# A two-layer image tower with routed experts: an earlier and shorter second batch of sorted rows, two expert tiles loaded and turned ahead of the last ranks, four output buffers

## The chip, the cores and the metric

The kernel runs on one core of one Trainium2 chip. The metric is the device time of one execution in microseconds (us). Engines are named as the profile names them: PE is TensorE (PEld its weight loads), DVE VectorE, ACT ScalarE, POOL GpSimd, SP the engine that here only issues transfers. Each engine works through its own queue in the order in which the program puts it there and waits at semaphores, so an instruction that waits also holds everything queued behind it on its engine.

## The reference, cut to what matters

```python
h = tok(x)                                  # 64 images x 36 positions, 128 features
h = h + attention0(layernorm(h))            # first layer
h = h + ffn0(layernorm(h))
h = h + attention1(layernorm(h))            # 2 highway layers, gated attention per image
# last layer (L1_ffn): attention, layernorm, then one expert of 8 per token
o = softmax(q @ k.T / 4) @ v @ Wo + bo
t = layernorm(x + o) * g + b                # 2304 tokens
probs = softmax(t @ gate_W + gate_b)        # 8 experts
idx, gw = argmax(probs), max(probs)
hid = gelu(t @ W1[idx] + b1[idx])           # 128 -> 512
out = gw * (hid @ W2[idx] + b2[idx])        # 512 -> 128
h = h + out
```

All data are float32. Each token needs only its own expert, so the kernel sorts the tokens by expert in DRAM and multiplies them in tiles of 128 rows that have one expert each.

## The kernel before, in words

The first block (tokens, first attention) is untouched. The second block treats the 2304 tokens in 22 groups of 108 (three images each), numbered 0 to 21. `pipeline` (L106) unrolls a software pipeline: in step s a stage with lag k handles group s - k; an engine runs the stages of one step in the order of its list, then those of the next step. Steps 10 to 15 are a hardware loop, the others are written out.

Routing is done in three batches of groups, bounded by `FIRST_END, SECOND_END = 10, 18`. For each batch DVE picks the winning expert per token (`tops`, `winners`, `totals`; L1219 to L1246), PE counts ranks with small bf16 products (`rank_batch`, L145 to L158), DVE turns ranks into row numbers (`put`, `settle_rows`; L1251 to L1260, which raise the semaphore `slots_done1`), and POOL sends each group's rows to their sorted places in DRAM with one indirect transfer per group (`send_row`, L902). When the second batch's counts are known, DVE lists those expert tiles that are sure to be full (`list_early`, `place_early`): `EARLY` = 8 of the 25 tiles. The other 17 wait for the last batch (`list_late`).

POOL also does three small things of every group in that pipeline: `root`, the inverse square root of a layernorm (L871, L874), which `nb` and `x` on DVE (L1372) wait for; `keys` (L892), which makes `kb`, the masked keys that the attention scores on PE (L1054) wait for; and `add_bo` (L898). `keys` is the first stage of a POOL step, with lag 5: group 21's is in step 26.

The chain of one group in the last layer is: `kb` (POOL) -> scores L1054 (PE) -> `less` L1484 (DVE) -> `ex` L1101 (ACT) -> turned L974 (PE) -> `pT` (ACT) -> L1029, the weighted values (PE) -> `on` (DVE) -> projection L1063 (PE) -> `y` L1478 (DVE) -> root (POOL) -> `nb` L1372 (DVE) -> turned L992 (PE) -> gate logits L1020 (PE) -> `lg_all` L1419 (DVE).

The expert block (`block2`) follows on each engine. SP loads a tile's normed rows `nt` (L1581) and later its other columns `rest` (L1585); PE turns `nt` (L1596), ACT applies gain and bias, DVE copies the expert's first weights `first_w` (L1665; those of tiles 0 and 1 earlier, L1647), PE multiplies (L1603), ACT applies the gelu (L1635), PE multiplies again (L1618), DVE adds the bias (`ye`, L1670), writes the destinations (`to`, L1676) and the scaled sum (`res`, L1681), and POOL sends the rows to the output with an indirect transfer (L1549). Every buffer there is a pair: `to` of tile t waits until the transfer of tile t - 2 has landed.

Of the kernel before, what the change touches and what calls it, by code (L numbers as in the profile page):

```python
# [29 lines left out]
P = 128  # L30
# [18 lines left out]
FIRST_END, SECOND_END = 10, 18  # L49
# [23 lines left out]
ExpertParts = namedtuple("ExpertParts", "sync gpsimd tensor scalar vector fetch_first")  # L73
# [16 lines left out]
class Tile:  # L90


    def __init__(self, u, c, lag, tiles):
        self.n = 2 * u + (c - lag)
        self.par = (c - lag) % 2
        self.half = u + (c - lag) // 2
        self.live = not isinstance(u, int) or 0 <= self.n < tiles
# [8 lines left out]
def pipeline(eng, stages, tiles, loop_from, loop_to):  # L106
# [4 lines left out]
    def step(u, c):  # L111
        for stage, lag in stages:
            t = Tile(u, c, lag, tiles)
            if t.live:
                stage(t)

    for i in range(2 * loop_from):
        step(i // 2, i % 2)
    with eng.Fori(loop_from, loop_to) as u:
        step(u, 0)  # L120
        step(u, 1)
    for i in range(2 * loop_to, last):
        step(i // 2, i % 2)
# [593 lines left out]
def block1(nc, ctx, sem, banks, V, col, row, Wident, w_head_mask, sent, h_all, xb_all, n_all, lg_all, hs_dram, stored,  # L717
# [104 lines left out]
    def _(sp):  # L822
# [15 lines left out]

        def keep_xb(t):
# [6 lines left out]
        def clear(t):  # L846
# [12 lines left out]
    def _(pool):  # L859
# [60 lines left out]
        def send_second(t):  # L920
            if not isinstance(t.n, int) or t.n <= SECOND_END or t.n > SECOND_END + 2:
                return
            if t.n == SECOND_END + 1:
# [3 lines left out]
                for g in range(3):  # L927
                    send_row(FIRST_END + g)
            else:
                for g in range(2):  # L930
                    send_row(FIRST_END + 3 + g)
# [6 lines left out]
        for g in range(FIRST_END + 5, SECOND_END):  # L938
            send_row(g)
# [8 lines left out]
    def _(pe):  # L948
# [137 lines left out]
        pe.wait_ge(s["hot_ready1"], 7)  # L1086
        rank_batch(nc, U0[0:G, 0:LAST_BATCH * EXPERTS], route, 2, SECOND_END, GROUPS).then_inc(s["ranks_done1"], 1)
        pe.wait_ge(s["hot_ready1"], 8)
        count_batches(nc, U0[0:G, LAST_BATCH * EXPERTS:(LAST_BATCH + 1) * EXPERTS], route, 3).then_inc(s["ranks_done1"], 1)
        experts.tensor(pe)  # L1090

    @block.scalar
    def _(act):
# [68 lines left out]
        def values(t):  # L1162
# [18 lines left out]
        act.wait_ge(s["less_found1"], 3)  # L1181
        nc.scalar.activation(route["expo"][:, SECOND_END:GROUPS, :], route["less"][:, SECOND_END:GROUPS, :], ACT.Exp)\
          .then_inc(s["expo_done1"], 1)
        act.wait_ge(s["expo_done1"], 3)
# [590 lines left out]
```

## Time and profile before

| | |
|---|---|
| three runs | 475.49, 476.17, 476.18 us; median 476.17 |
| the profiled execution | 473.86 us, of which the span on the core is 472.0 |
| busy share of the span | PE 83%, PEld 67%, ACT 65%, DVE 61%, POOL 41% |
| mean granted clock of TensorE | 0.901 of full |

The profiled execution spends 1.86 us outside the span that the trace covers. Three stretches of the trace concern the change. Up to about 400.9 us the last groups of the pipeline are worked off. Between 400.9 and 413 us the routing ends and the experts begin. From 413 us to 462 us PE multiplies expert tiles, and the rest is the last outputs' way to DRAM.

### The profile page before, as it was taken

To read this page: it belongs to the slowest core of one execution; us is meant where nothing else is said; L and a number is where in the kernel's file an instruction comes from. 1 tells how busy PE (TensorE), PEld (TensorE's weight loads), DVE (VectorE), ACT (ScalarE), POOL (GpSimd) and SP (SyncE) were. 2 spreads that over 40 slices of the span, in tenths; PEclk is the share of its full clock that TensorE was granted. 3 is DMA by queue.
4 is the path that set the end of the run, shared out by engine and by line. 5 is a ranking of instruction groups with operands and counts; after the bars stand their busy time and mean duration, and the time that the engine had idled before them with its cause. 6 is when DMAs were issued, how large, how long until landed. Compare 5 with 4: busy or idle time off the path is not lost.

```text
span 472.0 us, 12110 instructions
## 1 busy us (share of the span) xinstructions
PE 392.4 (83%) x3008; PEld 314.1 (67%) x3009; DVE 287.3 (61%) x1057; ACT 307.3 (65%) x1018; POOL 195.4 (41%) x378
## 2 busy tenths in 40 slices
PE   4859899999965148889999999999989984599991
PEld 4636667666644036667888788788777763589990
DVE  1435556657665434468877878878767666465551
ACT  1437577677754024488898889888868872467770
POOL 1424333343321122334454454454466647434442
PEclk9979899999995555699999999999989997599996
DMA  5566666556442099353354345330011112333330
GB/s 191 167 178 169 207 171 192 175 165 191 137 113 66 22 343 400 108 183 112 125 190 151 116 155 188 117 127 11 11 38 36 43 40 67 94 82 95 94 86 29
DMA packets 46732, 61.22 MB, mean 130 GB/s; under 512 B 23144, under 2 KB 39356, under 8 KB 45664
## 3 DMA queue, kind: packets, MB, share of 16 engines
q1 hardware_dynamic: 41392, 47.98, 32.6%
q10 hardware_dynamic: 2592, 7.08, 4.7%
q0 software_dynamic: 2704, 5.65, 3.9%
q8 instruction: 18, 0.29, 0.3%
q14 instruction: 26, 0.21, 0.2%
HBM read 43.70 MB, written 34.54 MB: 166 GB/s over the span
## 4 chain that ended last, share of the span: by engine, by line
PE 38%; issue 6%; ACT 6%; DVE 5%; POOL 4%; DMA 4%; DVEq 1%; SPq 0%; POOLq 0%; ACTq 0%
PE bank L1029 5%; PE bank L1603 5%; PE bank L1618 4%; PE bank L1072 3%; PE bank L974 2%; PE bank L992 2%; DMA sent<-hs_dram 2%; PE bank L957 2%; PE bank L983 2%; PE bank L984 2%; PE bank L958 2%; ACT pT L1126 2%; PE bank L1040 1%; PE bank L1054 1%; POOL sorted_dram L902 1%
## 5 line engine op out<-in xcount | busy, mean ns | idle before, releaser
L532 ACT ACTIVATE ex<-s,less 128x64 f32<-128x64 f32 x144 | 36.3, 336 | 18.8 <-DVE less L696 18.8
L1101 ACT ACTIVATE ex<-bank,less 108x108 f32<-108x108 f32 x176 | 44.5, 361 | 0.8 <-DVE less L1484 0.8
L874 POOL TENSOR_TENSOR rstd<-ve,pow_col 108x1 f32<-108x1 f32 x66 | 39.5, 598 | 5.2
L426 PE MATMUL bank<-w,patch 128*128 128x128 f32 x216 | 30.9, 297 | 8.6 <-DMA patch<-patches 6.3
L1635 ACT ACTIVATE hT<-bank,first_w 128x128 f32<-128x128 f32 x100 | 28.6, 369 | 14.4 <-PE bank L1603 14.4
L1029 PE MATMUL bank<-v,pT 108*108 108x68 f32 x352 | 37.3, 259 | 0.7 <-ACT pT L1126 0.7
L1549 POOL DMA_INDIRECT out<-res,to x25 | 24.0, 959 | 32.7 <-DVE res L1681 32.4
L690 DVE TENSOR_TENSOR s<-bank,bs 128x512 f32<-128x512 f32 x18 | 12.5, 692 | 39.5 <-DMA bs<-bd_dram 39.5
L1029 PEld LDWEIGHTS bank<-v,pT 108*108 108x108 f32 x352 | 35.1, 175 | 1.3 <-ACT pT L1126 0.9
L871 POOL TENSOR_TENSOR ve<-mv,eps_ 108x1 f32<-108x1 f32 x66 | 13.1, 199 | 51.5 <-DVE mv L1365 51.4
L426 PEld LDWEIGHTS bank<-w,patch 128*128 128x128 f32 x216 | 27.7, 205 | 9.4 <-DMA w<-weights 5.5
L892 POOL TENSOR_TENSOR kb<-kS,in_half 128x432 f32<-128x432 f32 x22 | 20.0, 907 | 30.4 <-ACT kS L1120 30.4
L1603 PE MATMUL bank<-t2T,first_w 128*128 128x128 f32 x200 | 29.1, 291 | 0.7 <-ACT t2T L1628 0.7
L1110 ACT ACTIVATE relu<-bank,cols 128x108 f32<-128x108 f32 x44 | 15.5, 351 | 21.2 <-PE bank L958 20.9
L902 POOL DMA_INDIRECT sorted_dram<-sent,slot x22 | 22.6, 1025 | 14.4 <-issue 8.9
L1618 PE MATMUL bank<-W_sb,hT 128*128 x200 | 28.0, 284 | 0.4 <-ACT hT L1635 0.4
L1386 DVE SCALAR_TENSOR_TENSOR mixb<-gate,mix 128x108 f32<-128x108 f32 x44 | 13.3, 303 | 23.9 <-POOL mix L882 17.2
L1603 PEld LDWEIGHTS bank<-t2T,first_w 128*128 128x128 f32 x200 | 26.0, 203 | 2.4 <-issue 1.1
L593 POOL TENSOR_TENSOR ve<-mv,eps 128x1 f32<-128x1 f32 x18 | 3.4, 192 | 56.4 <-DVE mv L710 56.4
L1618 PEld LDWEIGHTS bank<-W_sb,hT 128*128 128x128 f32 x200 | 25.1, 197 | 0.8 <-issue 0.6
L525 ACT ACTIVATE bd<-bank 128x1016 f32<-128x1016 f32 x18 | 18.3, 1016 | 11.1 <-PE bank L497 11.1
L992 PEld LDWEIGHTS bank<-w,x 108*128 108x128 f32 x44 | 7.5, 171 | 26.3 <-issue 20.5
(228 smaller groups left out, 1185.1 us busy)
## 6 DMA issues: line engine op xcount, KB each, us to landing
sorted_dram<-empty SPq DMA_DIRECT2D x16, 1217.4 KB, 6.1
bd_dram<-bd SPq DMA_DIRECT2D x18, 508.0 KB, 3.0
patch<-patches ACTq DMA_DIRECT2D x18, 384.0 KB, 3.6
bs<-bd_dram SPq DMA_DIRECT2D x36, 128.0 KB, 3.3
W_sb<-W SPq DMA_DIRECT2D x1, 2064.0 KB, 12.2
W_sb<-W SPq DMA_DIRECT2D x1, 2048.0 KB, 13.6
rest<-sorted_dram SPq DMA_DIRECT2D x25, 65.0 KB, 1.9
nt<-sorted_dram SPq DMA_DIRECT2D x25, 64.0 KB
```

Of the source, the lines that this page charges most:

```text
L426: mm = nc.tensor.matmul(AT["embed"][:, 0:P], patch[t.par][:, c * P:(c + 1) * P], W("tok", c * P, (c + 1) * P), start=(c == 0), stop=(c == ...
L525: nc.scalar.activation(bd[t.par][:, :].rearrange("p (b n) -> p b n", b=2), BD[:, :, 0:4 * REL], ACT.Identity).then_inc(bd_copied, 1)
L532: e = nc.scalar.activation(ex[t.par][:, h * IMAGES:(h + 1) * IMAGES], s1[t.par][:, h, :], ACT.Exp, bias=less[t.par][:, h:h + 1])
L874: nc.gpsimd.tensor_tensor(rstd[t.par][:, :], ve[t.par][:, :], pow_col[0:G, :], ALU.pow)\
L892: nc.gpsimd.tensor_tensor(kb[t.par][:, :, :], over(kS[t.par][:, :], 1, HALF, [P, HALF, G]), over(in_half1[:, :], 2, G, [P, HALF, G]), ALU. ...
L902: pool.indirect_dma_start(out=sorted_dram, out_offset=bass.IndirectOffsetOnAxis(ap=route["slot"][0:rows, g:g + 1], axis=0), in_=sent[0:row ...
L1029: mm = nc.tensor.matmul(T[0:G, b, at:at + FOUR], pT[t.par][:, h, :], v17[t.par][:, b * HALF:(b + 1) * HALF, :].rearrange("p h d -> p (h d) ...
L1101: e = nc.scalar.activation(ex[t.par][:, h, :], S[0:G, h // HALF, (h % HALF) * G:(h % HALF + 1) * G], ACT.Exp, bias=less[t.par][:, h:h + 1])
L1549: pool.indirect_dma_start(out=out, out_offset=bass.IndirectOffsetOnAxis(ap=to[t.par][:, 0:1], axis=0), in_=res[t.par][:, :], in_offset=Non ...
L1603: mm = nc.tensor.matmul(HT[t.par][:, c * P:(c + 1) * P], first_w[t.par][:, c * P:(c + 1) * P], tT[t.par][:, :], start=True, stop=True)
L1618: mm = nc.tensor.matmul(YB[t.par][:, 0:P], hT[t.par][:, c * P:(c + 1) * P], W2_sb[:, bass.ds(e * FF + c * P, P)], start=(c == 0), stop=(c ...
L1635: g = nc.scalar.activation(hT[t.par][:, c * P:(c + 1) * P], HT[t.par][:, c * P:(c + 1) * P], ACT.Gelu_apprx_tanh, bias=first_w[t.par][:, F ...
```

## The change: what it does

There are four edits.

1. `SECOND_END` is 17 instead of 18, so the second batch has groups 10 to 16 and the last batch 17 to 21. The picks, ranks and row numbers of the second batch come one pipeline step earlier. `EARLY` follows and is 7. The lists of sure tiles (`list_early`, `place_early`) stay in the steps where they were.
2. POOL's `send_second` runs from group 17's step on, at the end of the step in which the row numbers are made: groups 10 to 12, then 13 to 15, then 16. Before, they were sent as three and two, from two steps later in POOL's queue on, and three after the pipeline.
3. SP issues the loads of expert tiles 0 and 1 inside the pipeline (`load_first`), ahead of its last `keep` transfer. On PE the ranks and counts of the last batch stand behind the turning of tiles 0 and 1 and the first product of tile 0; on ACT the last exponentials and the table change for the gelu stand behind the gains of tiles 0 and 1.
4. `rest`, `to` and `res` have four buffers each instead of two, with the loops of SP, DVE and POOL over four tiles per turn. PE's and ACT's loops keep two.

```diff
-FIRST_END, SECOND_END = 10, 18
+FIRST_END, SECOND_END = 10, 17
...
+        def load_experts(t):
+            if isinstance(t.n, int) and t.n == GROUPS - 1:
+                experts.load_first(sp)
...
-            (clear, 0), (keep_xb, 2), (keep, 5)],
+            (clear, 0), (keep_xb, 2), (load_experts, 5), (keep, 5)],
             GROUPS, LOOP[0], CLEARS // 2)
-        for q in kept:
-            sp.wait_ge(q, 16 * GROUPS // 2)
...
         def send_second(t):
-            if not isinstance(t.n, int) or t.n <= SECOND_END or t.n > SECOND_END + 2:
+            if not isinstance(t.n, int) or t.n < SECOND_END or t.n > SECOND_END + 2:
                 return
-            if t.n == SECOND_END + 1:
+            if t.n == SECOND_END:
                 pool.wait_ge(s["slots_done1"], 2)
...
+            first = FIRST_END + 3 * (t.n - SECOND_END)
+            for g in range(first, min(first + 3, SECOND_END)):
+                send_row(g)
...
-        for g in range(FIRST_END + 5, SECOND_END):
-            send_row(g)
...
-        pe.wait_ge(s["hot_ready1"], 7)
-        rank_batch(nc, U0[0:G, 0:LAST_BATCH * EXPERTS], route, 2, SECOND_END, GROUPS).then_inc(s["ranks_done1"], 1)
...
+        def rank_last(t):
...
-            if not isinstance(t.n, int) or t.n != SECOND_END + 1:
+            if not isinstance(t.n, int) or t.n != GROUPS - 3:
...
-    rest = pair("rest", [P, ROW - P])
-    to = pair("to", [P, 1], I32)
-    res = pair("res", [P, P])
+    rest = four("rest", [P, ROW - P])
+    to = four("to", [P, 1], I32)
+    res = four("res", [P, P])
...
+    def load_first(sp):
+
+        sp.wait_ge(tiles_listed, 1)
+        sp.wait_ge(sorted_in, 16 * SECOND_END)
+        for i in range(2):
...
+            sp.dma_start(nt[i][:, :], in_tiles[bass.ds(at, 1), :, 0:P].rearrange("t p e -> (t p) e")).then_inc(nt_in[i], 16)
...
         def load_rest(t):
-            reused(sp, "res_done", t)
...
+            after(sp, s["res_done"], t.n - 3)
...
-        pipeline(pe, [(turn_n, 1), (hidden, 2), (read_expert, 3), (expert_out, 3)], SLOT_TILES, *LOOP)
+        pipeline(pe, [(turn_n, 1), (hidden, 2), (rank_last, 2), (read_expert, 3), (expert_out, 3)], SLOT_TILES, *LOOP)
...
-        pipeline(act, [(gain, 1), (gelu, 2)], SLOT_TILES, *LOOP)
+        pipeline(act, [(gain, 1), (weigh_last, 2), (gelu, 2)], SLOT_TILES, *LOOP)
...
         def destinations(t):
-            dve.wait_ge(rest_in[t.par], 16 * (t.half + 1))
-            after(dve, out_done[t.par], 16 * t.half)
...
+            dve.wait_ge(rest_in[t.ring], 16 * (t.round + 1))
+            after(dve, out_done[t.ring], 16 * t.round)
```

What stands in a row on POOL from group 20's `xb` on, in the kernel before (`kb` is L892, the only one left is group 21's; the first L902 is group 9's):

```order
L898 TENSOR_TENSOR xb<-x,bias_rows 108x128
L902 DMA sorted_dram<-sent,slot 19328x258
L892 TENSOR_TENSOR kb<-kS,in_half 128x432
L871 TENSOR_TENSOR ve<-mv,eps_ 108x1
L874 TENSOR_TENSOR rstd<-ve,pow_col 108x1
L898 TENSOR_TENSOR xb<-x,bias_rows 108x128
L871 TENSOR_TENSOR ve<-mv,eps_ 108x1
L874 TENSOR_TENSOR rstd<-ve,pow_col 108x1
L902 DMA sorted_dram<-sent,slot 19328x258 x3
L871 TENSOR_TENSOR ve<-mv,eps_ 108x1
L874 TENSOR_TENSOR rstd<-ve,pow_col 108x1
L902 DMA sorted_dram<-sent,slot 19328x258 x2
```

And in the changed kernel, where the same lines carry numbers higher by five:

```order
L903 TENSOR_TENSOR xb<-x,bias_rows 108x128
L907 DMA sorted_dram<-sent,slot 19328x258 x4
L897 TENSOR_TENSOR kb<-kS,in_half 128x432
L876 TENSOR_TENSOR ve<-mv,eps_ 108x1
L879 TENSOR_TENSOR rstd<-ve,pow_col 108x1
L903 TENSOR_TENSOR xb<-x,bias_rows 108x128
L907 DMA sorted_dram<-sent,slot 19328x258 x3
L876 TENSOR_TENSOR ve<-mv,eps_ 108x1
L879 TENSOR_TENSOR rstd<-ve,pow_col 108x1
L907 DMA sorted_dram<-sent,slot 19328x258
L876 TENSOR_TENSOR ve<-mv,eps_ 108x1
L879 TENSOR_TENSOR rstd<-ve,pow_col 108x1
```

Three sends of the second batch, the first of which waits for the row numbers, moved from behind group 21's `kb` and two roots to ahead of them.

On PE, from the last gate logits on (L1020), before:

```order
L1020 MATMUL bank<-w,tT 108x8
L145 MATMUL bank<-hotb,before_b 108x32
L147 MATMUL bank<-hot_sum_b,ones_b 108x32 x2
L150 MATMUL bank<-hotb,ones_b 108x24
L150 MATMUL bank<-hotb,ones_b 108x16
L150 MATMUL bank<-hotb,ones_b 108x8
L152 MATMUL bank<-base_b,ones_b 108x32
L158 MATMUL bank<-hot_sum_b,ones_b 108x8 x3
L1596 MATMUL bank<-w,nt 128x128 x2
L1603 MATMUL bank<-t2T,first_w 128x128 x4
```

And now:

```order
L1021 MATMUL bank<-w,tT 108x8
L1618 MATMUL bank<-w,nt 128x128 x2
L1625 MATMUL bank<-t2T,first_w 128x128 x4
L148 MATMUL bank<-hotb,before_b 108x40
L150 MATMUL bank<-hot_sum_b,ones_b 108x40 x2
L153 MATMUL bank<-hotb,ones_b 108x32
L153 MATMUL bank<-hotb,ones_b 108x24
L153 MATMUL bank<-hotb,ones_b 108x16
L153 MATMUL bank<-hotb,ones_b 108x8
L155 MATMUL bank<-base_b,ones_b 108x40
L161 MATMUL bank<-hot_sum_b,ones_b 108x8 x3
L1618 MATMUL bank<-w,nt 128x128
```

The two turns and the first product stand ahead of the ranks, which have one matmul more.

## Rows read from the trace of the kernel before

**Rows 1.** Timeline, PE, first tile's turn: start us, us, what, [idle before <-releaser]

```profile
406.61 0.45 PE L1596 MATMUL bank<-w,nt 128*128 128x128 f32 x1 [2.97 <-DMA nt<-sorted_dram]
```

**Rows 2.** Timeline, POOL and DVE, 381 to 396

```profile
381.62 0.91 POOL L892 TENSOR_TENSOR kb<-kS,in_half 128x432 f32<-128x432 f32 x1 [0.77 <-ACT kS L1120]
...
390.45 1.06 POOL L902 DMA_INDIRECT sorted_dram<-sent,slot  x1 [2.84 <-DVE slot L1260]
...
393.09 0.98 POOL L902 DMA_INDIRECT sorted_dram<-sent,slot  x1 [0.30 <-issue]
...
395.15 0.35 DVE L1372 TENSOR_SCALAR nb<-y,mv,rstd 108x128 f32<-108x128 f32 x1 [0.58 <-POOL rstd L874]
```

**Rows 3.** Timeline, POOL and PE, the first batch's first send

```profile
341.85 1.13 POOL L902 DMA_INDIRECT sorted_dram<-sent,slot  x1 [4.42 <-issue]
...
344.39 0.31 PE L992 MATMUL bank<-w,x 108*128 108x108 f32 x1 [1.45 <-DVE x L1372]
```

**Rows 4.** Timeline, PE and DVE, the second batch's picks and row numbers

```profile
379.28 0.42 DVE L1372 TENSOR_SCALAR x<-sent,mv,rstd 108x128 f32<-108x128 f32 x1 [0.65 <-POOL rstd L874]
...
381.07 1.65 PE L1029 MATMUL bank<-v,pT 108*108 108x68 f32 x16
...
383.40 0.22 DVE L1219 TENSOR_REDUCE top<-lg_all 108x8 f32<-108x64 f32 x1
...
386.15 1.65 PE L1029 MATMUL bank<-v,pT 108*108 108x68 f32 x16
...
388.66 0.23 DVE L1251 TENSOR_TENSOR slot_h<-bank,hotb 108x64 f32<-108x64 f32 x1 [0.29 <-PE bank L1020]
```

**Rows 5.** Timeline, the last group's chain and its gate logits

```profile
385.17 0.35 DVE L1372 TENSOR_SCALAR nb<-y,mv,rstd 108x128 f32<-108x128 f32 x1
...
386.63 1.06 DVE L1484 TENSOR_REDUCE less<-bank 108x8 f32<-108x864 f32 x1
...
400.36 0.53 PE L1020 MATMUL bank<-w,tT 128*108 128x8 f32 x2 [0.53 <-ACT tT L1120]
```

**Rows 6.** Windows of 1 us: busy of PE, PEld, DVE, ACT, POOL, PEclk, DMA, GB/s

```profile
344.00:345.00 1.00, 0.61 (x3) 0.49 (x3) 0.83 (x4) 0.26 (x1) 0.79 (x3) 0.85 0.05 14
...
396.00:397.00 1.00, 0.53 (x2) 0.43 (x2) 0.86 (x5) 0.41 (x1) 0.69 (x2) 0.50 0.22 66
```

**Rows 7.** Timeline, PE and DVE, from the last ranks to the third tile

```profile
402.56 0.27 PE L145 MATMUL bank<-hotb,before_b 108*108 108x32 bf16 x1 [1.67 <-DVE hotb L1237]
...
403.68 0.19 DVE L1251 TENSOR_TENSOR slot_h<-bank,hotb 108x32 f32<-108x32 f32 x1 [0.74 <-PE bank L158]
...
407.85 1.92 PE L1603 MATMUL bank<-t2T,first_w 128*128 128x128 f32 x8
...
411.10 0.43 DVE L1665 COPY first_w<-W_sb 128x516 f32 x1 [2.59 <-ACT hT L1635]
...
413.19 1.06 PE L1603 MATMUL bank<-t2T,first_w 128*128 128x128 f32 x8
...
413.41 0.29 DVE L1670 TENSOR_TENSOR ye<-bank,b_sb 128x128 f32<-128x128 f32 x1 [1.88 <-PE bank L1618]
```

**Rows 8.** Timeline, the last three tiles

```profile
457.69 1.06 PE L1618 MATMUL bank<-W_sb,hT 128*128 x8
...
460.50 0.96 POOL L1549 DMA_INDIRECT out<-res,to  x1 [0.80 <-DVE res L1681]
...
460.96 1.15 PE L1618 MATMUL bank<-W_sb,hT 128*128 x8 [0.43 <-ACT hT L1635]
...
463.03 0.15 DVE L1676 CAST to<-rest 128x1 int32<-128x1 f32 x1 [2.06 <-DMA out<-res,to]
...
465.52 0.95 POOL L1549 DMA_INDIRECT out<-res,to  x1 [0.30 <-issue]
```

**Rows 9.** Groups by line, 418 to 456: count, busy, mean ns, idle before <-releasers

```profile
L1603 PEld LDWEIGHTS bank<-t2T,first_w 128*128 128x128 f32 x152 | 18.4, 191 | 1.5 <-issue 1.1
...
L1676 DVE CAST to<-rest 128x1 int32<-128x1 f32 x19 | 2.9, 154 | 6.9 <-issue 3.7 <-DMA out<-res,to 3.2
```

More of the change, by code:

```diff
@@ L90, with __init__ @@
 class Tile:
-    def __init__(self, u, c, lag, tiles):
-        self.n = 2 * u + (c - lag)
+    def __init__(self, u, c, lag, tiles, steps=2):
+        self.n = steps * u + (c - lag)
         self.par = (c - lag) % 2
-        self.half = u + (c - lag) // 2
+        self.half = steps // 2 * u + (c - lag) // 2
+        if steps == 4:
+            self.ring = (c - lag) % 4
+            self.round = u + (c - lag) // 4
         self.live = not isinstance(u, int) or 0 <= self.n < tiles
@@ L103, in after, with pipeline @@
         eng.wait_ge(sem, count)
-def pipeline(eng, stages, tiles, loop_from, loop_to):
+def pipeline(eng, stages, tiles, loop_from, loop_to, steps=2):
     last = tiles + max(lag for _, lag in stages)
@@ L112, in step @@
         for stage, lag in stages:
-            t = Tile(u, c, lag, tiles)
+            t = Tile(u, c, lag, tiles, steps)
             if t.live:
                 stage(t)
-    for i in range(2 * loop_from):
-        step(i // 2, i % 2)
+    for i in range(steps * loop_from):
+        step(i // steps, i % steps)
     with eng.Fori(loop_from, loop_to) as u:
[L120 to L123, printed above, removed]
+        for c in range(steps):
+            step(u, c)
+    for i in range(steps * loop_to, last):
+        step(i // steps, i % steps)
 def last_read(eng, users_of, user, t, tiles):
@@ L1180, in _, with weigh_last @@
             GROUPS, *LOOP)
[L1181 to L1184, printed above, removed]
-        nc.scalar.activation(route["table_warm"][:, :], route["expo"][:, SECOND_END, 0:1], ACT.Gelu_apprx_tanh)
-        experts.scalar(act)
+        def weigh_last(t):
+            if not isinstance(t.n, int) or t.n != 0:
+                return
+            act.wait_ge(s["less_found1"], 3)
+            nc.scalar.activation(route["expo"][:, SECOND_END:GROUPS, :], route["less"][:, SECOND_END:GROUPS, :], ACT.Exp)\
+              .then_inc(s["expo_done1"], 1)
+            act.wait_ge(s["expo_done1"], 3)
+            nc.scalar.activation(route["table_warm"][:, :], route["expo"][:, SECOND_END, 0:1], ACT.Gelu_apprx_tanh)
+        experts.scalar(act, weigh_last)
     @block.vector
@@ L1516, in pair, with four @@
         return [sb(f"{name}{i}", shape, dt) for i in range(2)]
+    def four(name, shape, dt=F32):
+        return [sb(f"{name}{i}", shape, dt) for i in range(4)]
     NT, YB = [banks[4][:, p, :] for p in range(2)], banks[2:4]
```

63 lines of the change are left out of this document (32 added, 31 removed).

## The prediction

> **What bounds the kernel now.** I read the chain of waits first. Up to about 412 us it runs through the chain of the pipeline's groups, then through the last sends, and from there through PE's expert products to the last output transfers. The timelines of the three stretches show why. In the first, PE ends the last gate logits at 400.36 + 0.53 = 400.89 [rows 5]; I call that moment L. In the second, PE has nothing but the last ranks and waits 2.97 us for the first tile's rows, which start to be turned at 406.61 [rows 1]; the first product starts at 407.85 and runs at half clock [rows 7]. In the third PE is the bound: from 418 to 456 its weight loads for the first product stood still for 1.5 us in all, 1.1 of it for nothing that the profile shows [rows 9]. At the end DVE waits 2.06 us for an output buffer [rows 8]. The reader is to see that any gain must come between L and the third tile, or after the last product, and that whatever delays L is paid in full, as PE has no other work there.
>
> **Part A, the earlier second batch: what POOL now holds back.** DVE's picks take 385.17 - 383.40 = 1.77 us [rows 4, 5]. They move one step ahead, to just before a step in which DVE idled 0.65 us, so `x` of group 21 and all behind it come 1.77 - 0.65 = 1.1 late [rows 4]. Group 19's weighted values then run at 381.07 + 1.1 = 382.2. Ranks and `slot_h` follow such a start by 388.66 - 386.15 = 2.51, so at 384.7; the first send follows `slot_h` by 390.45 - 388.66 = 1.79, so at 386.5 [rows 2, 4]. Three sends take from 390.45 to 393.09 + 0.98 = 394.07, that is 3.62, so until 390.1 [rows 2]. Only then comes `kb` of group 21, which ran at 381.62 before, and ends 0.91 later at 391.0 [rows 2]. Queued behind it are group 18's root and group 21's `xb`. After its sends POOL needs 395.15 - 394.07 = 1.08 until `nb` starts on DVE [rows 2], so `nb` of group 18 starts at 392.1 instead of 385.17 [rows 5]: 6.9 late. `less` of group 21 waits behind it on DVE, and for the scores, which need `kb`; it is 6.9 late too. Who waits for POOL here is thus the whole last group.
>
> The same thing has happened once in this trace: POOL waited for the first batch's row numbers, its send came at 341.85 after 4.42 us idle, and PE stood 1.45 us for `x`, which hung on POOL's root behind that send [rows 3]. There `kb` was not behind it.
>
> Between `less` and L two things change. The root of group 20 is no longer behind three sends, so the 0.58 that DVE waited for it goes: -0.6 [rows 2]. And PE stands idle for some 5 us, from about 386 to 391. After its 1.45 us idle the clock fell to 0.85 within the next window; in the sparse stretch around 396 it was 0.50, that is 1.2 GHz [rows 3, 6]. So I expect half clock behind the 5 us. Eight weight chunks take 1.92 at half and 1.06 at full clock, 1.8 times as long [rows 7]; group 20's weighted values (1.65 [rows 4]) then take 1.3 more, of which I take 1.0, since ACT's exponentials lie beside a part. The bounds are 0 (the clock holds) and 3.4 (1.65 twice and some 0.95 of turning, all at 1.8 times).
>
> Sum for L: 6.9 - 0.6 + 1.0 = +7.3. Bounds: without DVE's 1.1, and with the lists that DVE makes in those steps lying wholly beside the chain (up to 1.5), +3.7 without a clock term; +9.7 with the largest.
>
> **Part B, two tiles ahead of the last ranks.** After `kb` POOL has four sends of 1.2 and two roots left, so all its rows are under way by about 400, and DVE lists the tiles ahead of L. The loads of tiles 0 and 1 then land ahead of L as well, and the 2.97 us go. The first tile's turn to its product is 407.85 - 406.61 = 1.24 [rows 1, 7]: the product starts at L + 1.3 and ends, still at half clock, at L + 3.2. The ranks, with `slot_h` behind them, take 403.68 - 402.56 = 1.12 [rows 7]: `slot_h` at L + 4.35. Before it was at 403.68, L + 2.8. So DVE's late work is later by 1.6 after L, while PE's product is earlier by 5.7. What is late next is DVE. From `slot_h` to the end of the second part of the late list it worked 411.10 - 2.59 - 403.68 = 4.83 us [rows 7]: until L + 9.2, and `first_w` of tile 2 follows at L + 9.4. Before, it was at 411.10, L + 10.2: a gain of only 0.8. Then `ye` of tile 0 no longer waits 1.88 for PE [rows 7], as PE has done that product at about L + 8.2; this gives 1.8. From tile 5 on PE is the bound again. Part B gives -2.6 against L. Left without cover by this: PE waits about 2 us for tile 2's weights.
>
> Tile 7 is the first that needs the last batch, one more group and one tile sooner. Five sends at 3.62 / 3 = 1.2 or a little more start by L + 4.35 + 1.79 = L + 6.1, the last at about L + 11.2. Tile 7's turn is due at about L + 18. The 7 us between hold a landing and a load, for which PE's wait was 2.97 before [rows 1]. I cost it at nothing; if that cover were gone, each microsecond too late would be one in the sum.
>
> **Part C, four buffers.** At the end a send started 460.50 - (457.69 + 1.06) = 1.75 after PE's product where no buffer was waited for [rows 8]. The last product ends at 462.11, so its send could start at 463.86 instead of 465.52 [rows 8]: -1.66. In the loop DVE's waits for output transfers, 3.2 us, are as long as its register loads before other tiles (3.7 by issue), and no wait of PE names DVE [rows 9]: I take 0. The bounds are -1.5, all of PE's idle time there, and +0.5 for DVE's longer loop body, about one of its longest waits.
>
> The Trainium skill (Trainium Kernel Development and Optimization, Best Practices) gives double buffering as the way to lay transfers beside compute. By that rule alone, the deeper ring should shorten the loop wherever an engine waits for a transfer; it does wait here, and the rows show that it is not the engine that sets the pace. By the rule the sum would be lower by up to the bound above, by the rows by nothing.
>
> The Trainium skill (TensorE: Matmul & The Clock Gate, Why this matters for your kernels) warns that long idle gaps between bursts of matmuls bring the clock back to the half rate. It speaks against this change, which makes one gap of 5 us; the rows show the same after a shorter one. Without it the sum is lower by 1.0.
>
> **Sum.** +7.3 - 2.6 - 1.66 + 0 = +3.0 us. The profiled execution took 473.86; it would take 476.9. It lies 2.31 below the median of the runs, which gives 476.17 + 3.0 = 479.2.
>
> **Rivals.** First, the clock falls a second time, in the 2 us in which PE waits for tile 2's weights. For it: the fall behind 1.45 us idle [rows 3, 6]. Against it: the clock may not have risen again by then at all. The next products would be about 0.86 longer each [rows 7], two or three of them before PE is at pace: +1.5 to 2.5, that is about 481.2.
>
> Second, faster: POOL's hold is short, because the last group's chain has slack. The price: parts B and C give 4.3, so the change is faster if L moves by less than 4.3. For it: `kb` ended at 382.53 and `less` started only at 386.63, 4.1 later [rows 2, 5]. If the row numbers were ready as POOL comes to them, near 381, `kb` would end near 385.4, L would move by 1 to 2 and the time be about 473.5. Against it: the ranks of the batch need group 19's step on PE, not before 381.07 [rows 4], so the sends cannot start before 385.
>
> Third, about the same: the hold lies mostly beside DVE's lists and the clock holds (L +4.9), or the loop gains its 1.5 on top of the main sum. That gives +0.3 to +1.5, about 477.
>
> Fourth, the edit does not do what it says: if the tiles were not loaded ahead of L, because the list is made only in group 20's step, part B would give nothing and the time be 481.8. On DVE that list stands ahead of group 21's `y`, with two more engines and a root between it and L, so I count this among the first rival.
>
> **How the numbers follow.** Main case, +2.0 to +4.3: 0.55. Second fall of the clock or late tiles: 0.2. Faster: 0.12. Near the same: 0.13. What a measurement of this kernel can tell from no change is about 0.2%, or 0.95 us; of the third rival about half lies within it and half above, and a small part of the main case's lower end is within too. So faster 0.12, same 0.09, slower 0.79. The main case's own range is 478.1 to 480.5; the range from 476.0 to 481.9 takes in the third rival and most of the first, and leaves out the second.
>
> **What would show it.** In the changed kernel's trace: on POOL the first send of the second batch after an idle time of some 5 us, ended by DVE's row numbers, and the last `kb` about 9 us later than before, near 391; PE idle for about 5 us ahead of the last scores, and half clock behind it; the last gate logits near 408; the first product 1.3 us behind them; PE waiting for `first_w` at the third tile; the last two sends spaced as the others, with no wait of `to` for an output transfer. I am wrong if the last gate logits move by less than 4 us, if the sends of the second batch start before 385, or if the first products stay as far behind L as before.

## The result, and the profile after

| | before | after |
|---|---|---|
| median of 20 runs each, same chips | 475.62 us (472.97 to 478.92) | 480.06 us (474.39 to 484.0) |
| the profiled execution, its span | 473.86, 472.0 us | 478.45, 476.5 us |
| mean granted clock | 0.901 | 0.889 |

The ratio of the times is 1.008, with a 95% interval of 1.0055 to 1.0105: the changed kernel is slower by 2.6 to 5.0 us. Forecast were 479.2 us and, for the profiled execution, 476.9; measured were 480.06 and 478.45. The ratios below come from undisturbed executions alone; of two kernels, `ranks_first` and `later_busy_third`, the profile fell on a disturbed one, so only single intervals of their traces are used.

The parts of the page that name the busy time, after (us, share of the span, instructions):

```profile
span 476.5 us, 12061 instructions
...
PE 399.4 (84%) x3008; PEld 320.5 (67%) x3009; DVE 287.8 (60%) x1057; ACT 307.2 (64%) x1018; POOL 194.9 (41%) x378
```

PE was busy for 392.4 us before, with the same 3008 matmuls. The number of matmuls is the same and the mean granted clock fell from 0.901 to 0.889, so I read the 7 us more of PE time as the same work at a lower clock; not all of it lies on the path.

Two executions of one kernel can be shifted against each other by some microseconds before the change begins: group 20's scores, the last thing that both kernels do alike, start at 379.19 before and at 378.23 after. I call that start A and compare intervals from it. In the trace after, lines on DVE carry numbers higher by nine than before, POOL's and ACT's by five, PE's by one; in the expert block they are L1618 (turn), L1625 and L1640 (the two products), L1687 (`first_w`), L1692 (`ye`), L1698 (`to`), L1703 (`res`), L1562 (output transfer). In experiments that add or drop lines these numbers shift by a few.

**The hold on POOL.** Timeline, after, POOL and DVE, the stretch of [rows 2, 4, 5]: start us, us, what, [idle before <-releaser]:

```profile
381.04 1.65 PE L1030 MATMUL bank<-v,pT 108*108 108x68 f32 x16
...
383.49 0.22 DVE L1260 TENSOR_TENSOR slot_h<-bank,hotb 108x56 f32<-108x56 f32 x1 [0.24 <-PE bank L1021]
...
385.23 0.98 POOL L907 DMA_INDIRECT sorted_dram<-sent,slot  x1 [5.34 <-DVE slot L1269]
...
387.79 0.97 POOL L907 DMA_INDIRECT sorted_dram<-sent,slot  x1 [0.30 <-issue]
388.78 0.92 POOL L897 TENSOR_TENSOR kb<-kS,in_half 128x432 f32<-128x432 f32 x1
...
389.81 0.61 PE L1052 MATMUL bank<-apart,member 64*108 64x432 bf16 x2 [4.03 <-issue]
...
390.70 0.35 DVE L1381 TENSOR_SCALAR nb<-y,mv,rstd 108x128 f32<-108x128 f32 x1 [5.78 <-POOL rstd L879]
...
391.89 1.06 DVE L1493 TENSOR_REDUCE less<-bank 108x8 f32<-108x864 f32 x1
```

POOL stands for 5.34 us at the semaphore of the row numbers, then issues three sends, and only then makes the last group's `kb`. PE stands idle for 4.03 us, and DVE for 5.78. The profile puts PE's 4.03 down to `issue`, which means that it shows no releaser; but PE's next work in its order is the scores that need `kb`, and it starts 0.11 us after `kb` ends. The Trainium skill (TensorE: Matmul & The Clock Gate, Architectural detail: the array is 16× 32×32, not 1× 128×128) calls GpSimd's queue strictly first in, first out for each of its cores. The trace agrees: `kb`, queued behind the third send, starts 0.02 us after that send ends at 388.76.

**The clock behind it.** Windows of the trace, after (bounds, length, busy of PE, PEld, DVE, ACT, POOL with counts, PEclk as a share of 2.4 GHz, DMA share, GB/s), and the three rows of PE in that stretch:

```profile
387.00:388.00 1.00, 0.00 (x0) 0.00 (x0) 0.00 (x0) 0.00 (x0) 0.70 (x2) 1.00 0.20 70
388.00:389.00 1.00, 0.00 (x0) 0.00 (x0) 0.00 (x0) 0.00 (x0) 0.98 (x2) 0.57 0.39 112
389.00:390.00 1.00, 0.20 (x2) 0.23 (x4) 0.00 (x0) 0.00 (x0) 0.92 (x3) 0.50 0.36 112
394.00:395.00 1.00, 1.00 (x8) 1.00 (x7) 0.00 (x0) 1.00 (x5) 0.94 (x2) 0.50 0.37 112
```

```profile
392.01 3.02 PE L1030 MATMUL bank<-v,pT 108*108 108x68 f32 x16
...
399.16 3.15 PE L1030 MATMUL bank<-v,pT 108*108 108x68 f32 x16 [0.38 <-ACT pT L1131]
...
408.21 0.53 PE L1021 MATMUL bank<-w,tT 128*108 128x8 f32 x2 [0.53 <-ACT tT L1125]
```

The clock falls to 1.2 GHz within PE's idle time and stays there, also from 390 to 395, where PE is busy throughout. Both groups' weighted values run at half clock; before they took 1.65 [rows 4] and 1.74. L, the end of the last gate logits, is at 408.74.

**Behind L.** Timeline, after, PE and DVE, the stretch of [rows 1, 7], and windows of its end:

```profile
408.60 0.67 PE L1618 MATMUL bank<-w,nt 128*128 128x128 f32 x2
409.60 2.08 PE L1625 MATMUL bank<-t2T,first_w 128*128 128x128 f32 x8 [0.34 <-ACT t2T L1650]
...
412.65 0.20 DVE L1260 TENSOR_TENSOR slot_h<-bank,hotb 108x40 f32<-108x40 f32 x1 [1.78 <-PE bank L161]
412.72 1.91 PE L1625 MATMUL bank<-t2T,first_w 128*128 128x128 f32 x8
...
417.84 0.43 DVE L1687 COPY first_w<-W_sb 128x516 f32 x1 [0.24 <-DVE skipped L1306]
...
418.37 1.61 PE L1625 MATMUL bank<-t2T,first_w 128*128 128x128 f32 x8 [2.29 <-issue]
419.77 1.92 PE L1640 MATMUL bank<-W_sb,hT 128*128 x8
...
421.69 1.33 PE L1625 MATMUL bank<-t2T,first_w 128*128 128x128 f32 x8
```

```profile
415.00:416.00 1.00, 1.00 (x8) 0.84 (x6) 0.44 (x3) 0.82 (x4) 0.70 (x2) 0.78 0.32 94
416.00:417.00 1.00, 0.08 (x1) 0.00 (x0) 0.41 (x2) 0.46 (x1) 0.70 (x2) 1.00 0.13 41
417.00:418.00 1.00, 0.00 (x0) 0.00 (x0) 0.69 (x4) 0.00 (x0) 0.69 (x2) 1.00 0.73 181
418.00:419.00 1.00, 0.63 (x5) 0.66 (x6) 0.74 (x4) 0.00 (x0) 1.00 (x1) 0.93 0.71 160
419.00:420.00 1.00, 1.00 (x7) 1.00 (x7) 0.90 (x5) 0.00 (x0) 0.70 (x2) 0.50 0.29 89
```

The first product starts 0.86 us behind L, where it stood 6.96 behind it. PE then waits 2.29 us for the third tile's weights, whose copy on DVE ends at 418.27. The clock had just risen and falls again, so three products take 1.61, 1.92 and 1.33 instead of 1.06 to 1.13.

**The end.** Timeline, after, the last two products, to be held against [rows 8]:

```profile
465.71 1.11 PE L1640 MATMUL bank<-W_sb,hT 128*128 x8
...
467.19 1.15 PE L1640 MATMUL bank<-W_sb,hT 128*128 x8 [0.37 <-ACT hT L1657]
...
468.46 0.96 POOL L1562 DMA_INDIRECT out<-res,to  x1 [0.89 <-DVE res L1703]
...
468.70 0.14 DVE L1698 CAST to<-rest 128x1 int32<-128x1 f32 x1
...
469.98 0.96 POOL L1562 DMA_INDIRECT out<-res,to  x1 [0.56 <-issue]
```

`to` waits for no output transfer any more, and the last send starts 1.64 us behind the last product instead of 3.41.

### The profile page after: what moved, and what is told of

Same layout as the page of the kernel before. It is cut to its first block, busy times and chain, and to the rows that moved or that the text cites. A ratio compares the mean times of both kernels' runs of the same rounds, so it can differ in the third digit from the quotient of the medians.

```text
span 476.5 us, 12061 instructions
## 1 busy us (share of the span) xinstructions
PE 399.4 (84%) x3008; PEld 320.5 (67%) x3009; DVE 287.8 (60%) x1057; ACT 307.2 (64%) x1018; POOL 194.9 (41%) x378
## 2 busy tenths in 40 slices
DMA packets 46732, 61.22 MB, mean 128 GB/s; under 512 B 23144, under 2 KB 39356, under 8 KB 45664
## 4 chain that ended last, share of the span: by engine, by line
PE 42%; issue 7%; ACT 6%; DVE 5%; POOL 3%; DMA 2%; DVEq 0%; POOLq 0%; ACTq 0%; SPq 0%
PE bank L1030 7%; PE bank L1625 6%; PE bank L1640 5%; PE bank L1073 3%; PE bank L975 3%; PE bank L993 2%; DMA sent<-hs_dram 2%; PE bank L958 2%; PE bank L984 2%; PE bank L985 2%; ACT pT L1131 2%; PE bank L959 2%; PE bank L1055 2%; PE bank L1041 1%; PE bank L1064 1%
## 5 line engine op out<-in xcount | busy, mean ns | idle before, releaser
L1030 PE MATMUL bank<-v,pT 108*108 108x68 f32 x352 | 40.1, 271 | 0.4 <-ACT pT L1131 0.4
L1030 PEld LDWEIGHTS bank<-v,pT 108*108 108x108 f32 x352 | 37.9, 186 | 1.2 <-ACT pT L1131 0.7
L1562 POOL DMA_INDIRECT out<-res,to x25 | 24.0, 959 | 26.7 <-DVE res L1703 25.1
L1625 PE MATMUL bank<-t2T,first_w 128*128 128x128 f32 x200 | 30.0, 297 | 2.9 <-issue 2.3
L1625 PEld LDWEIGHTS bank<-t2T,first_w 128*128 128x128 f32 x200 | 26.7, 208 | 5.0 <-issue 3.4
L1640 PE MATMUL bank<-W_sb,hT 128*128 x200 | 28.7, 289 | 0.4 <-ACT hT L1657 0.4
L1640 PEld LDWEIGHTS bank<-W_sb,hT 128*128 128x128 f32 x200 | 25.7, 201 | 0.7 <-issue 0.6
```

What stands on the lines that cost most here:

```text
L1030: mm = nc.tensor.matmul(T[0:G, b, at:at + FOUR], pT[t.par][:, h, :], v17[t.par][:, b * HALF:(b + 1) * HALF, :].rearrange("p h d -> p (h d) ...
L1562: pool.indirect_dma_start(out=out, out_offset=bass.IndirectOffsetOnAxis(ap=to[t.ring][:, 0:1], axis=0), in_=res[t.ring][:, :], in_offset=N ...
L1625: mm = nc.tensor.matmul(HT[t.par][:, c * P:(c + 1) * P], first_w[t.par][:, c * P:(c + 1) * P], tT[t.par][:, :], start=True, stop=True)
L1640: mm = nc.tensor.matmul(YB[t.par][:, 0:P], hT[t.par][:, c * P:(c + 1) * P], W2_sb[:, bass.ds(e * FF + c * P, P)], start=(c == 0), stop=(c ...
```

## The experiments

My theory after the result: POOL's wait for the row numbers, put ahead of the last `kb`, costs what the change loses; a good part of that cost is the clock, once behind PE's idle time and once more at the third tile; the four buffers are a gain. The rivals: the loss lies in the ranks behind the first product, or in the earlier border itself. The intervals of all runs, in us:

| kernel | A to the last `kb` | A to L | L to first product | L to third product | L to last send | A to the end | time against before |
|---|---|---|---|---|---|---|---|
| before | 2.43 | 21.70 | 6.96 | 12.30 | 64.63 | 92.8 | 1 |
| after | 10.55 | 30.51 | 0.86 | 9.63 | 61.24 | 98.3 | 1.008 (1.0055 to 1.0105) |
| `after_again` | 11.30 | 31.24 | 0.85 | 9.62 | 60.93 | 98.7 | 1.0103 (1.0062 to 1.0143) |
| `send_later` | 3.36 | 23.57 | 0.85 | 9.60 | 61.20 | 91.3 | 0.9915 (0.9873 to 0.9957) |
| `busy_pe` | 10.64 | 30.88 | 0.85 | 9.61 | 59.88 | 97.3 | 1.0002 (0.996 to 1.0045) |
| `busy_pe_24` | 10.54 | 29.27 | 0.85 | 9.61 | 59.91 | 95.7 | 1.0028 (0.9992 to 1.0063) |
| `buffers_only` | 2.43 | 22.63 | 6.99 | 12.37 | 62.79 | 91.9 | 0.9938 (0.9902 to 0.9974) |
| `ranks_first` | 11.43 | 31.38 | 3.77 | 8.67 | 59.27 | 97.2 | 1.0042 (1.0007 to 1.0077) |
| `later_no_early_tiles` | 3.36 | 24.70 | 4.36 | 9.88 | 60.25 | 91.5 | 0.9884 (0.9841 to 0.9927) |
| `later_busy_third` | 3.36 | 24.81 | 0.85 | 9.55 | 59.82 | 91.2 | 0.9925 (0.9889 to 0.996) |
| `later_ranks_first` | 3.35 | 24.55 | 3.77 | 8.64 | 59.16 | 90.3 | 0.9907 (0.9877 to 0.9938) |
| `end18_later` | 2.43 | 22.68 | 6.10 | 14.56 | 65.87 | 95.1 | 1.0057 (1.0023 to 1.0091) |

### The changed kernel once more

The same code again, as a measure of how far two executions differ.

> The changed kernel once more, for a second trace and a time on the same chip as the next three. Expected: 1.008 of the kernel before; in the trace the first send of the second batch after more than 5 us idle and the last gate logits 28 to 31 us behind the scores of group 20, against 21.7 in the kernel before.

The hold, the half clock (weighted values 3.02 and 3.15) and the second fall came again. L came 31.24 us behind A, just beyond the 28 to 31 expected. A to the end differs by 0.5 us from the first profile.

A to L differs more between executions of kernels that are alike, or nearly so, up to L: 21.70 before and 22.63 with the buffers alone, 30.51 and 31.24 with the hold, 23.57, 24.55 and 24.70 with later sends. In the first pair the difference is the clock, which had fallen in the second profile by group 21's weighted values (3.15 us, where before took 1.74):

```profile
395.24 3.15 PE L1036 MATMUL bank<-v,pT 108*108 108x68 f32 x16 [0.37 <-ACT pT L1136]
```

So a difference of A to L by a microsecond does not by itself show an effect of an edit. From L to the last send after, `after_again` and `send_later`, which are alike there, agree within about 0.3.

### The sends one group later

```diff
-            if not isinstance(t.n, int) or t.n < SECOND_END or t.n > SECOND_END + 2:
+            if not isinstance(t.n, int) or t.n < SECOND_END + 1 or t.n > SECOND_END + 1 + 2:
-            if t.n == SECOND_END:
+            if t.n == SECOND_END + 1:
-            first = FIRST_END + 3 * (t.n - SECOND_END)
+            first = FIRST_END + 3 * (t.n - SECOND_END - 1)
```

> All of the change, but the second batch's sends begin one pipeline step later: POOL makes the last group's kb, a root and xb first and only then waits for the row numbers. Theory (POOL's hold in front of kb delays the last group, and that delays the last gate logits by some 8 us): the last kb starts near 381, the last gate logits end near 401 to 402 as in the kernel before, and the time is about 473.5 us, 2 below the kernel before and 6.5 below the changed one. Rival (the earlier picks and ranks on DVE and PE delay the group, not POOL): the last gate logits stay beyond 405 and the time beyond 477.

Timeline of this kernel, POOL:

```profile
380.19 0.91 POOL L897 TENSOR_TENSOR kb<-kS,in_half 128x432 f32<-128x432 f32 x1 [1.69 <-ACT kS L1125]
...
383.85 1.06 POOL L907 DMA_INDIRECT sorted_dram<-sent,slot  x1 [1.54 <-DVE slot L1269]
```

`kb` waits for ACT again, and POOL's wait for the row numbers, now behind it, is 1.54. From 1.008 to 0.9915 is 1.65% or 7.9 us, for three numbers in one stage; the traces give 7.0 from A to the end. A to L falls by 6.94, and L to the last send stays at 61.2. So the hold is the cause of the loss, and what the change gains behind L is still there without it. I had expected 2 us below the kernel before; the ratio gives 4.0, the trace 1.5 from A to the end. The rival with L beyond 405 falls: L is at 400.40.

A to L is 1.9 longer than before. Up to `less` of group 21 this kernel is 2.8 late (A + 10.24 against A + 7.44), and behind it 0.9 comes back (13.33 to L against 14.26). Of the 2.8, 0.93 is there by group 19's weighted values (A + 2.81 against A + 1.88), behind DVE's picks; the `kb` that comes 0.93 later is the same delay, and the scores start only 4.58 after it ends. For the rest, the windows of this kernel show one more dip of the clock (PEclk is the last figure but two):

```profile
384.00:385.00 1.00, 1.00 (x8) 1.00 (x6) 0.00 (x0) 0.04 (x1) 0.91 (x1) 0.50 0.11 28
385.00:386.00 1.00, 1.00 (x6) 0.67 (x7) 0.52 (x2) 0.85 (x1) 0.79 (x1) 0.50 0.52 139
```

Group 21's scores take 1.33 there against 0.89. The dip is seen; what set it off was not tried.

### PE kept busy while it waits

Ahead of PE's wait for group 21's `kb`, 44 (then 24) small matmuls write into the bank that the scores overwrite. They add work and nothing to the output.

```diff
         def scores(t):
             done(pe, "q_copied", t)
+            if isinstance(t.n, int) and t.n == GROUPS - 1:
+                bank_read(pe, "s", t)
+                for i in range(44):          # 24 in the second kernel
+                    at = slice(i % 2 * ROWS, (i % 2 + 1) * ROWS)
+                    nc.tensor.matmul(S[0:G, i % 2, 0:HALF * G], member[at, :], apart[at, :], start=True, stop=True)
             done(pe, "kb_done", t)
```

> The changed kernel with 44 small bf16 matmuls put on PE ahead of its wait for the last kb; they write into the scores' bank, which the real scores overwrite. Theory (the half clock that follows PE's 4 us of standing still lengthens the last groups' products: two weighted values of 3.0 us instead of 1.65): group 20's weighted values take 1.65 us, the last gate logits end 2 to 3 us sooner than in the changed kernel, and the time is about 477.5. Rival (the time is only in POOL's hold, and PE's products lie beside other engines' work): the time stays at 480 within 0.5 us.

> As busy_pe, with 24 small matmuls instead of 44, which end before kb comes. Theory (the half clock costs 2 to 3 us of the last group's delay): the weighted values of group 20 at 1.65 us, the last gate logits 2 us sooner behind group 20's scores than in the changed kernel, and a ratio to the kernel before of about 1.002. Rival (the clock costs nothing, as the products lie beside other engines' work): 1.008.

Timelines of PE, with 44 and then with 24:

```profile
387.09 5.66 PE L1052 MATMUL bank<-apart,member 64*108 64x432 bf16 x44
392.59 0.34 PE L1057 MATMUL bank<-apart,member 64*108 64x432 bf16 x2
393.74 1.65 PE L1030 MATMUL bank<-v,pT 108*108 108x68 f32 x16
```

```profile
388.54 2.40 PE L1052 MATMUL bank<-apart,member 64*108 64x432 bf16 x24
...
394.08 2.56 PE L1030 MATMUL bank<-v,pT 108*108 108x68 f32 x16
```

With 44 the added work ran 2.8 us past the end of `kb`, so the scores were later than after by 14.50 - 11.94 = 2.6, measured from A; yet L came only 0.4 later, as the group behind ran at full clock. L had been expected 2 to 3 us sooner. With 24 nothing overran and L came 1.2 earlier than after and 2.0 earlier than in `after_again`, for the 2 expected, though group 20's weighted values took 2.56 and not the expected 1.65, as the clock fell during them. By the ratios the two are faster than after by 3.7 and 2.5 us though PE does more. The traces from A to the end give 1.0 and 2.6, and the medians of all their runs, taken in the same way as 480.06 to 475.62 (1.0093), are 1.0073 (478.33 to 474.86) and 1.0032 (477.07 to 475.54), that is 1.0 and 2.9 us. So about 2.5 us is well borne out with 24 matmuls, and with 44 the gain is open between 1 and 3.7. That the clock is a cost on the path shows best from `less` of group 21 to L: 16.85 and 16.84 in the two profiles of the changed kernel, 15.45 and 15.71 with PE kept busy. It is not the larger part, for with PE kept busy the kernel still isn't faster than before, while `send_later` is.

A second thing showed here. The third product starts as far behind L as after (9.61), but PE's wait ahead of it is shorter, 1.46 with 44 and 1.80 with 24 instead of 2.29, the clock doesn't fall, and L to the last send is 59.9 instead of 61.2. The second fall is 1.3 us, and it doesn't come every time.

### The four buffers alone

Border, positions of the sends, early tiles and ranks are put back as before; only `rest`, `to` and `res` keep four buffers.

```diff
-FIRST_END, SECOND_END = 10, 17
+FIRST_END, SECOND_END = 10, 18
...
-        experts.tensor(pe, rank_last)
+        rank_last(None)
+        experts.tensor(pe, lambda t: None)
```

> The kernel before with four buffers for rest, to and res and nothing else of the change. Theory (the only gain is that the send before the last no longer waits for a buffer): 1.7 us below the kernel before, the products' pace unchanged at about 2.03 us a tile. Rival (the loop gains too): 3 us or more below. Rival (the longer loop bodies eat the gain): no difference.

L to the last send falls from 64.63 to 62.79, by 1.84, while L to the last product stays (61.22 and 61.16). So the whole gain lies behind the last product. The ratio of 0.9938 (1.2 to 4.7 us faster) agrees with the 1.84 and with the 1.7 expected; it is too wide to tell them from the rival's 3.

### The ranks ahead of the first product again

```diff
         def rank_last(t):
-            if not isinstance(t.n, int) or t.n != 0:
-                return
...
-        experts.tensor(pe, rank_last)
+        rank_last(None)
+        experts.tensor(pe, lambda t: None)
```

and the same for the exponentials on ACT. The tiles are still loaded early.

> The changed kernel with the last ranks, exponentials and table change back in front of the experts' turns and first product; the two loads stay ahead. Theory (DVE's late lists set the third tile, so what delays the ranks delays it): slot_h comes at about 2.8 us behind the last gate logits instead of 3.9, the third product starts about 1 us sooner, and the time is about 1 us below the changed kernel, 479. Rival (the new order is what brings the gain of the two early tiles): 1 us or more above the changed kernel, 481.

The first product is 2.9 us later behind L (3.77 instead of 0.86), yet the third is 1.0 earlier (8.67 instead of 9.63) and the last send 2.0 earlier. Here PE's first product isn't what sets the pace: DVE's late list is, which needs the ranks, and behind them the third tile's weights. `later_ranks_first` below shows the same stretch at 59.16. The time of 1.0042 lies 1.8 us below after's 1.008, where 1 was expected, but the intervals overlap. So the first rival has a part, some 2 us by the trace, and the kernel is still slower than before without it.

### Sends later, with the parts of the early start taken apart

Three kernels on top of `send_later`. In `later_no_early_tiles` SP's early loads go and the ranks stand first; in `later_ranks_first` the loads stay and the ranks stand first; in `later_busy_third` all stays as in `send_later`, and 8 matmuls that add nothing to the output (16 in the profile's count) fill PE's wait for the third tile:

```diff
+            if isinstance(t.n, int) and t.n == 2:
+                reused(pe, "hT_ready", t)
+                for i in range(8):
+                    nc.tensor.matmul(HT[t.par][:, i % FC * P:(i % FC + 1) * P], Wident, tT[t.par][:, :], start=True, stop=True)
             done(pe, "first_ready", t)
```

> The version with the sends one step later, but tiles 0 and 1 loaded and turned behind the last ranks as in the kernel before; four buffers and SECOND_END = 17 stay. It prices the early tiles alone. Theory (DVE's late lists set the third tile, so the early tiles bring little): 1.5 us above the version with them, a ratio of about 0.995. Rival (they bring the whole 5 us by which the first product comes sooner): a ratio of 1.002 or more. Rival (they bring nothing): 0.9915.

> The version with the sends one step later, plus 8 additional matmuls on PE while it waits for the third tile's weights; they write where tile 2's first product then writes. Theory (PE's 2.3 us of standing still there lets the clock fall again and the next products run at 1.6 to 1.9 us): the clock stays full from there on, the products of tiles 3 and 4 start 1 to 1.5 us sooner behind tile 2's, and the ratio is about 0.989. Rival (DVE sets those tiles, the clock does not matter): no product starts sooner, and 0.9915.

> The changed kernel with two edits: the second batch's sends one group later on POOL (as in send_later), and the last batch's ranks and exponentials again ahead of the first product (as in ranks_first); tiles 0 and 1 are still loaded early. Theory (the ranks behind the first product cost what the early product saves, because TensorE then idles at the third tile and its clock falls): the sends' gain and the ranks' gain add. From the end of the last gate logits to the last output send 61.20 us in send_later and 59.27 in ranks_first, so 59.3 here, with products of 1.13 to 1.16 us from the third on; time 471.33 - 1.9 = about 469.4, ratio to before about 0.987. Rival (the second fall of the clock comes with the early tiles themselves, not with the place of the ranks): 61.2 again, ratio 0.9915, and the third product at 1.6 us. Rival (noise: the two kernels cannot be told apart in time): ratio 0.989 to 0.992 with 59.3 in the trace.

Timelines of PE: the first tile's turn in `later_no_early_tiles`, then the filled wait in `later_busy_third` and the third product behind it:

```profile
407.47 0.45 PE L1620 MATMUL bank<-w,nt 128*128 128x128 f32 x1 [0.45 <-DMA nt<-sorted_dram]
```

```profile
415.84 1.95 PE L1625 MATMUL bank<-t2T,w 128*128 128x128 f32 x16
418.00 1.16 PE L1629 MATMUL bank<-t2T,first_w 128*128 128x128 f32 x8 [0.20 <-DVE first_w L1691]
418.99 1.06 PE L1644 MATMUL bank<-W_sb,hT 128*128 x8
```

Without any early load PE waits only 0.45 for the first tile's rows instead of 2.97 [rows 1]: with the border at 17 and the sends under way during the last groups, the rows are there in time. L to the last send is then 60.25 against 62.79 in `buffers_only`. That 2.5 is the earlier border and sends. The early loads bring another 1.1 (59.16), and the ranks behind the first product take 2.0 back (61.20). Of these 2.0, 1.4 is the second fall of the clock: with the wait filled, the last send is at 59.82. So the early tiles with the ranks behind the first product, as the change has them, are a loss of 1.0 behind L (61.20 against 60.25).

The times don't resolve this: 0.9884, 0.9925, 0.9907 and 0.9915 for `send_later` have intervals that overlap. The kernel without early tiles was expected at 0.995, which lies outside its interval; the one with the filled wait at 0.989, which lies just inside. In particular the expected gain of 1.9 us of `later_ranks_first` over `send_later` is seen in the trace behind L and not in the time, as its rival of noise had it. All four beat both kernels, by about 1%, 3.5 to 5.5 us against before; the choice among them is open.

How much of that is more than the four buffers is open too. `buffers_only` stands at 0.9938, and its interval overlaps with each of the four. From A to the end it takes 91.9 us in the trace, and `later_no_early_tiles`, `later_ranks_first` and `send_later` take 91.5, 90.3 and 91.3: most of what the border and the early tiles gain behind L is lost ahead of it.

### The border back at 18

`send_later` with eight groups in the second batch and four in the last.

```diff
-FIRST_END, SECOND_END = 10, 17
+FIRST_END, SECOND_END = 10, 18
```

> send_later with the end of the second batch set back from 17 to 18: eight groups are sent in the second batch, in threes behind groups 19, 20 and 21, and the last batch has four. It tells what the earlier border is worth by itself. Theory (the border serves the last batch's hand-over, not the rate): the sends of the second batch now end one group later, behind the last keys on POOL, so the early loads of tiles 0 and 1 cannot be complete when the last gate logits end; from there to the first product 2 to 5 us instead of 0.85, but the last batch is one group shorter. Last output send 61 to 63 us behind the end of the last logits, ratio to before 0.992 to 0.997. Rival (the border is worth nothing): the first product 0.85 us behind the logits, last send 61.2, ratio 0.9915 as send_later. Rival (the border costs, by ranks that then stand among the attention's last matmuls): the logits themselves end 1 us or more earlier relative to group 20's scores (22.6 instead of 23.57), ratio 0.989.

Timeline, PE, the first tile's turn of this kernel:

```profile
407.23 0.45 PE L1618 MATMUL bank<-w,nt 128*128 128x128 f32 x1 [5.05 <-DMA nt<-sorted_dram]
```

L comes 0.9 earlier behind A than in `send_later`, with `kb` back at 2.43, as the second rival expected. Over these profiles A to L is 21.70 to 22.68 with the border at 18 and 23.57 to 24.70 with it at 17 and the sends later, so 0.9 is the least that a pair gives and 3.0 the most. But the rows of the second batch leave last at 401.63, and PE waits 5.05 us for them. As the last ranks are queued behind that tile, all of DVE's late work is late too: the third product is at L + 14.56, the last send at L + 65.87. That is worse than before, by time as well (1.0057). I had expected the send at 61 to 63 and the ratio at 0.992 to 0.997, and had not reckoned that the ranks would wait behind rows that are late. So the earlier border costs 0.9 to 3.0 ahead of L and gives 2.5 behind it (`later_no_early_tiles` against `buffers_only`); without it the early tiles and the ranks behind them cost much more than they bring. Both rivals fall by the time.

## Why the prediction was right, and where it was not

Direction and mechanism held: slower, by POOL's hold ahead of the last `kb`. By the steps, from A on both sides (+8.8 - 1.6 - 1.8 = +5.4 from A to the end against +3.0 forecast, though the medians are but 4.4 apart and the ratio gives 3.8). That 480.06 lies only 0.9 from the forecast 479.2 is in part luck: the terms, added up in the trace, were 2.4 short.

- **The chain to the sends.** Forecast from A: weighted values of group 19 at 3.0, `slot_h` at 5.5, first send at 7.3, `kb` ended at 11.8, `nb` at 12.9. Measured: 2.8, 5.3, 7.0, 11.5, 12.5. Each step is right within 0.4, and always a little high: DVE's delay by the picks was 0.9 and not 1.1, and the rest adds up behind it. `less` moved by 13.66 - 7.44 = 6.2, not 6.9.
- **The root's wait of 0.58.** It went, as `nb` of group 20 starts in the trace after with no wait.
- **The clock before L: the term that was mis-sized.** `less` to L took 408.74 - 391.89 = 16.85, and 14.26 before. With the 0.6 gone, 3.2 is left for the clock, where I had put 1.0. I had let only group 20's weighted values run slow. In fact the clock didn't come back before L at all, so group 21's took 3.15 too: 1.37 + 1.41 = 2.8 for the two. The 3.2 lies within the bound of 3.4 that I gave for this term, but I chose the value near the low end, by counting one group. The two kernels with PE kept busy show the term from the other side: `less` to L is 15.45 and 15.7 there, and in `send_later`, with both groups at full clock, 13.33.
- **L.** +8.8 instead of +7.3.
- **Part B.** The first product at L + 0.9 (forecast 1.3), `slot_h` at L + 3.9 (4.35), `first_w` of tile 2 at L + 9.1 (9.4), tile 2's product 2.7 earlier against L than before (forecast 2.6), PE's wait there 2.29 (2). Up to here the part was right. From there to the sixth product 1.1 was lost again: the clock fell a second time, which was the first rival, at 0.2 with late tiles. It measured -1.6 in place of -2.6. The rival took place in part: the fall is there in the three profiles in which PE waits 2.10 to 2.29 us at this place (after, `after_again`, `send_later`) and not in the two with 1.46 and 1.80, and it costs 1.3 and not 1.5 to 2.5.
- **Tile 7.** Turned at 428.18, L + 19.4, with no wait: covered, as costed.
- **Part C.** -1.77 after and -1.84 alone, for -1.66. In the loop the DVE waits for output transfers went (its idle time there put down to issue grew from 3.7 to 5.3 us), and the time from the start of the sixth to the end of the last product stayed (42.05 before, 41.95 after, 41.91 with the buffers alone). So nothing there, as the rows had said. The Trainium skill's rule of double buffering (Trainium Kernel Development and Optimization, Best Practices), taken one step deeper, gave here what the rows allowed: nothing in the loop, 1.8 where the waiting engine is last.

Where the fault was: of a clock that has fallen I priced only the next piece of work. The rows had the answer, as the stretch around 396 in the kernel before stood at half clock [rows 6] with PE half idle. The step after the hold is just such a stretch. The same trace had a case the other way: the fall of [rows 3, 6] was over by 349, with PE busy throughout from 345, and behind the hold the clock did not come back in five such microseconds. Why it did in one case and not in the other is open.

```profile
345.00:346.00 1.00, 1.00 (x6) 0.92 (x6) 0.87 (x4) 0.39 (x2) 0.93 (x1) 0.50 0.00 0
348.00:349.00 1.00, 1.00 (x12) 1.00 (x11) 0.64 (x3) 0.51 (x2) 0.92 (x4) 0.94 0.00 0
```

## What to carry to other kernels

A wait written into an in-order queue is a wait for all that stands behind it. Before a transfer is moved ahead "as soon as its data are due", look at what is queued behind it on the engine that issues it and who waits for that: here three numbers that put the sends behind the last keys were worth 7.9 us, twice what the whole change had lost. And an earlier start is worth only what its successor can use: the early first product gained nothing, since the third tile's weights hang on the ranks that it pushed back. And where one edit of several is as good as the rest together, measure it alone: four buffers by themselves come within the noise of the best kernel here.

## What the runs showed that I had not expected

- The clock can stay at 1.2 GHz for long once it has fallen: from 389 to 415 in the trace after, with PE busy throughout from 390 to 395. It rose in the window of 415, just ahead of PE's 2.29 us wait, and had fallen again by 419.
- A somewhat shorter wait at the same place did not bring it down. It fell behind 2.29, 2.10 and 2.28 us (after, `after_again`, `send_later`) and behind 1.98 (`end18_later`), and held over 1.46 and 1.80. That is no rule: in the kernel before it fell behind 1.45 us idle [rows 3, 6]. The third product of `busy_pe` and of `busy_pe_24`, and the windows of `busy_pe`:

```profile
418.77 1.13 PE L1630 MATMUL bank<-t2T,first_w 128*128 128x128 f32 x8 [1.46 <-ACT t2T L1655]
```

```profile
419.96 1.13 PE L1630 MATMUL bank<-t2T,first_w 128*128 128x128 f32 x8 [1.80 <-issue]
```

```profile
417.00:418.00 1.00, 0.31 (x2) 0.00 (x0) 0.89 (x4) 0.46 (x1) 0.90 (x1) 0.82 0.37 110
418.00:419.00 1.00, 0.23 (x2) 0.26 (x3) 0.63 (x2) 0.00 (x0) 0.69 (x2) 1.00 0.40 86
419.00:420.00 1.00, 1.00 (x11) 1.00 (x11) 0.82 (x4) 0.06 (x1) 0.69 (x2) 1.00 0.51 160
```

- Work that is thrown away can pay: with 24 added matmuls the kernel is about 2.5 us faster than without, and with 44 by 1.0 to 3.7. The Trainium skill (TensorE: Matmul & The Clock Gate, Why this matters for your kernels) advises against long idle gaps between bursts; these two runs agree, and show what filling a gap of 4 us was worth here.
